# First H of a graph network and iterated feed-forward kernel written straight into PSUM, with VectorE's opening work spread over ScalarE and GpSimd

### What does this kernel compute?

```python
# adj: (64, 128, 128) relation ids 0..4; x: (64, 128, 128)
def gnn(x, relation, weight, bias):          # R = 4 relations
    masks = (relation[None] == rel_ids[:, None, None, None])
    h = einsum('rbnm,bmd->rbnd', masks, x)
    return einsum('rbnd,rdo->bno', h, weight) + bias
def step(h):                                 # repeated 30 times
    h = h + 0.01 * tanh(h)
    h = h * sigmoid(h)
    h = layernorm(h, ln_w, ln_b)
    return einsum('bsc,dc->bsd', h, W) + b
x1  = x + gnn(layernorm(x), adj, ...)
out = x1 + scan(step, layernorm(x1), 30 steps)
```

### Which lines change?

The first H of graphs 0 to 3 is computed by ScalarE, of 4 to 7 by VectorE; those in `IN_PSUM` go straight into PSUM, whose columns TensorE has opened before with a matmul of zeros (`open_columns`), and the six copies of H by TensorE are gone. The low part of duo 3 and the first two operations of the roots of duos 2 and 3 go from VectorE to GpSimd. VectorE's masks of the last piece are put between its root steps, and step 0 takes the order of all steps.

```diff
@@ opening constants
+OPEN_ORDER = (0, 1, 2, 3, 6, 7)
...
@@ -345,10 +348,28 @@
             pool.wait_ge(hi_ready[3], 1)
             for j in range(PER_WAVE):
                 with_bias(j)
+            pool.wait_ge(xn_ready[3], 1)
+            nc.gpsimd.tensor_tensor(part[:, 1, 3], xn[:, 3], part[:, 0, 3], ALU.subtract).then_inc(lo_ready[3], 1)
             nc.gpsimd.tensor_tensor(fw_w[:], fw_sb[:], lnw_row, ALU.mult).then_inc(fw_scaled, 1)
+            with_bias(2)
             nc.gpsimd.tensor_tensor(fw_b[:], fw_sb[:], lnb_row, ALU.mult).then_inc(fw_scaled, 1)
-            for j in range(PER_WAVE, DUOS):
-                with_bias(j)
+            with_bias(3)
+
+            def first_root_start(j):
+
+                w, at = divmod(j, PER_WAVE)
+                of_duo = blocks(factors[:, w, at * DUO * BLOCK:(at + 1) * DUO * BLOCK])
+                pool.wait_ge(root_op[w], root_ops(w, 0))
+                pool.wait_ge(stats_ready[j], 2)
+                v = st[:, j].rearrange("p (g k) -> p g k", k=3)[:, :, 2]
+                nc.gpsimd.tensor_scalar(of_duo[:, :, V_AT:V_AT + 3 * DEGREE:3],
+                                        v.unsqueeze(2).to_broadcast([P, DUO, DEGREE]), P * EPS, 1.0, ALU.add,
+                                        ALU.mult).then_inc(duo_root[j], 1)
+                pool.wait_ge(duo_root[j], 1)
+                y = of_duo[:, :, Y_AT - 1:Y_AT - 1 + 3 * (DEGREE + 1)].rearrange("p g (a b) -> p g a b", b=3)
+                bits = of_duo[:, :, V_AT].unsqueeze(2).unsqueeze(3).to_broadcast([P, DUO, DEGREE + 1, 2])
+                nc.gpsimd.tensor_scalar(y[:, :, :, 1:3].bitcast(I32), bits.bitcast(I32), -0.5, MAGIC, ALU.mult,
+                                        ALU.add).then_inc(duo_root[j], 1)
 
             def with_b_raw(j):
                 pool.wait_ge(x1_ready[j], 1)
@@ -366,6 +387,8 @@
             pool.wait_ge(w_mean_step, 2)
             nc.gpsimd.tensor_scalar(w_cent[:], fw_w[:], w_mean[:, 0:1], HSCALE, ALU.subtract, ALU.mult).then_inc(
                 w_cent_ready, 1)
+            first_root_start(2)
+            first_root_start(3)
             pool.wait_ge(bt_copied, 1)
             nc.gpsimd.tensor_tensor(b_raw[:], bt_sb[:], fb_row, ALU.add).then_inc(b_raw_ready, 1)
             pool.wait_ge(b_raw_ready, 1)
@@ -440,6 +463,14 @@
             for g in range(H_BANKS, GRAPHS):
                 copy_h(g)
 
+            def first_h(g):
+
+                j, e = divmod(g, DUO)
+                act.wait_ge(first_shift, 1)
+                act.wait_ge(opened, OPEN_ORDER.index(g) + 1)
+                nc.scalar.activation(u_ps[g], x1[:, j, e], ACT.Identity, bias=mean_r[:, 0, g:g + 1],
+                                     scale=root_of(g)).then_inc(h_ready[g], 1)
+
             def turned_weights():
                 act.wait_ge(w_turned, 1)
                 nc.scalar.copy(w_eff[:], wt_ps).then_inc(w_eff_ready, 1)
@@ -454,13 +485,13 @@
             def h_of(i, g):
 
                 j, e = divmod(g, DUO)
-                return u_ps[g] if g in IN_PSUM and i > 0 else H[:, j, e]
+                return u_ps[g] if g in IN_PSUM else H[:, j, e]
 
             def tanh(i, j):
 
                 for e in range(DUO):
                     wait_h(i, j * DUO + e)
-                source = gt_of_duo[j] if j * DUO in IN_PSUM and i > 0 else H[:, j]
+                source = gt_of_duo[j] if j * DUO in IN_PSUM else H[:, j]
                 nc.scalar.activation(T[:, j], source, ACT.Tanh, scale=1.0 / HSCALE).then_inc(tanh_ready[j * DUO], 1)
 
             def tanh_of_graph(i, g):
@@ -494,14 +525,21 @@
                 act.wait_ge(group_op[GROUP_OF[j]], ROOT_OPS * (i + 1))
                 nc.scalar.activation(V[:, j, e], result_ps[g], ACT.Copy, scale=root_of(g)).then_inc(scaled[g], 1)
 
+            first_h(1)
+            first_h(0)
             tanh_of_graph(0, 1)
             for i in range(STEPS):
                 tanh_of_graph(i, 0)
+                if i == 0:
+                    first_h(2)
                 tanh_of_graph(i, 2)
                 if i == 0:
+                    first_h(3)
+                    tanh_of_graph(0, 3)
                     turned_weights()
                 silu_of_graph(i, 1)
-                tanh_of_graph(i, 3)
+                if i > 0:
+                    tanh_of_graph(i, 3)
                 tanh(i, 2)
                 tanh_of_graph(i, 6)
                 silu_of_graph(i, 0)
@@ -636,11 +674,16 @@
             low(1)
             x_stats(2)
             x_stats(3)
-            root_steps(0, 1, 0, 2)
+            root_step(0, 1, 0)
+            masks(2, (0,))
+            root_step(0, 1, 1)
+            masks(2, (1,))
+            root_step(0, 1, 2)
+            masks(2, (2,))
             shift(2)
             shift(3)
+            masks(2, (3,))
             high(2)
-            masks(2, range(R))
             high(3)
             low(2)
 
@@ -656,41 +699,44 @@
 
             def first_h(g):
                 j, e = divmod(g, DUO)
-                if j < PER_WAVE:
-                    wait_root(1, 0)
-                else:
-                    wait_duo_root(j)
-                ts(H[:, j, e], x1[:, j, e], mean_of(g), root_of(g), ALU.subtract, ALU.mult).then_inc(h_ready[g], 1)
+                wait_duo_root(j)
+                if g in IN_PSUM:
+                    dve.wait_ge(opened, OPEN_ORDER.index(g) + 1)
+                ts(u_ps[g] if g in IN_PSUM else H[:, j, e], x1[:, j, e], mean_of(g), root_of(g), ALU.subtract,
+                   ALU.mult).then_inc(h_ready[g], 1)
+
+            def first_scan(j):
+
+                w, at = divmod(j, PER_WAVE)
+                columns = slice(at * DUO * BLOCK, (at + 1) * DUO * BLOCK)
+                dve.wait_ge(duo_root[j], 2)
+                nc.vector.tensor_tensor_scan(root[:, w, columns], factors[:, w, columns], coefs[:, factor_of(1), columns],
+                                             0.0, ALU.mult, ALU.add).then_inc(duo_root[j], 1)
 
             add_gnn(0)
-            low(3)
             x1_stats(0)
             add_gnn(1)
             x1_stats(1)
-            dve.wait_ge(fw_scaled, 2)
             root_step(1, 0, 0)
+            dve.wait_ge(fw_scaled, 1)
             nc.vector.reduce_sum(w_mean[:], fw_w[:], AX.X).then_inc(w_mean_step, 1)
             root_step(1, 0, 1)
-            nc.vector.reduce_sum(b_sum[:], fw_b[:], AX.X)
-            root_step(1, 0, 2)
             dve.wait_ge(w_mean_step, 1)
             ts(w_mean[:], w_mean[:], 1.0 / P, None, ALU.mult).then_inc(w_mean_step, 1)
+            root_step(1, 0, 2)
+            wait_root(1, 0)
+            stt(out=mean_r[:, 0], in0=moment(0, 1), scalar=-1.0, in1=blocks(root[:, 0])[:, :, ROOT_AT], op0=ALU.mult,
+                op1=ALU.mult).then_inc(first_shift, 1)
             add_gnn(2)
-            first_h(1)
-            first_h(0)
             x1_stats(2)
-            first_h(2)
-            duo_root_step(1, 2, 0)
-            first_h(3)
-            duo_root_step(1, 2, 1)
+            dve.wait_ge(fw_scaled, 2)
+            nc.vector.reduce_sum(b_sum[:], fw_b[:], AX.X).then_inc(w_mean_step, 1)
+            first_scan(2)
+            first_h(4)
+            first_h(5)
             add_gnn(3)
-            duo_root_step(1, 2, 2)
             x1_stats(3)
-            first_h(4)
-            duo_root_step(1, 3, 0)
-            first_h(5)
-            duo_root_step(1, 3, 1)
-            duo_root_step(1, 3, 2)
+            first_scan(3)
             first_h(6)
             first_h(7)
 
@@ -804,21 +850,26 @@
             for c in range(PARTS):
                 gather(6, c)
                 gather(7, c)
-            for g in range(H_BANKS, GRAPHS):
+            no_bits = zeros[:].bitcast(F16)[:, 0:P]
+
+            def open_columns(g):
+
+                nc.tensor.matmul(u_ps[g], no_bits, no_bits, start=True, stop=True).then_inc(opened, 1)
+
+            weigh(4)
+            pe.wait_ge(x1_ready[0], 1)
+            pe.wait_ge(x1_ready[1], 1)
+            pe.wait_ge(h_copied, 6)
+            for g in (0, 1, 2, 3):
+                open_columns(g)
+            for g in (5, 6, 7):
                 weigh(g)
 
             pe.wait_ge(w_cent_ready, 1)
+            pe.wait_ge(w_mean_step, 3)
             pe.wait_ge(ident_ready, 1)
             nc.tensor.transpose(wt_ps, w_cent[:], ident[:])
             nc.tensor.transpose(bt_ps, b_sum[:].to_broadcast([P, P]), ident[:]).then_inc(w_turned, 1)
-
-            def first_h_plus_tanh(g):
-
-                j, e = divmod(g, DUO)
-                pe.wait_ge(h_ready[g], 1)
-                nc.tensor.matmul(u_ps[g], ident[:], H[:, j, e], start=True, stop=False)
-                pe.wait_ge(tanh_ready[g], 1)
-                nc.tensor.matmul(u_ps[g], ident[:], T[:, j, e], start=False, stop=True).then_inc(sum_ready[g], 1)
 
             def plus_tanh(i, g):
 
@@ -844,25 +895,23 @@
                 nc.tensor.matmul(result_ps[g], g_t[:, j, e], w_eff[:], start=False, stop=True,
```

(30 more changed lines are left out.)

### What did one profiled run look like?

How to read it: one execution, slowest core, us unless ns; L and a number is a source line. 1 busy time by engine, 2 the same in 40 slices (tenths; PEclk the granted TensorE clock), 3 DMA queues, 4 the chain that set the end, 5 groups by cost and what they waited for, 6 DMA issues and landing times.

```text
span 153.4 us, 4249 instructions; the slowest of 8 cores (152.7 to 153.4 us)
## 1 busy us (share of the span) xinstructions
PE 147.5 (96%) x1212; PEld 139.0 (91%) x1212; DVE 143.8 (94%) x520; ACT 136.3 (89%) x533; POOL 62.7 (41%) x253
## 2 busy tenths in 40 slices
PE   7979999999999999999999999999999999999990
PEld 7857989999999999999999999999999999999990
DVE  1798999999999999999999999999999999999992
ACT  4395479999999999999999999999999999999980
POOL 4005625655543343444343344444434334344430
PEclk9999999999999999999999999999999999999999
DMA  6710000000000000000000000000000000000003
GB/s 130 241 56 4 2 0 2 2 4 0 0 2 4 2 0 4 0 2 0 4 4 0 0 6 0 0 0 6 0 2 0 4 0 0 2 9 0 0 0 137
DMA packets 1607, 2.43 MB, mean 16 GB/s; under 512 B 176, under 2 KB 816, under 8 KB 1584
## 3 DMA queue, kind: packets, MB, share of 16 engines
q1 hardware_dynamic: 1152, 1.64, 3.1%
q10 hardware_dynamic: 432, 0.52, 1.7%
HBM read 1.64 MB, written 0.52 MB: 14 GB/s over the span
## 4 chain that ended last, share of the span: by engine, by line
PE 80%; DVE 10%; DMA 4%; issue 2%; ACT 1%; POOL 0%; SPq 0%; DVEq 0%; POOLq 0%
PE ps L844 35%; PE ps L827 25%; PE ps L833 15%; PE ps L838 4%; DMA x_in<-in_x 4%; DVE st L528 2%; DVE H L663 1%; DVE part L606 1%; DVE o_sb L727 1%; DVE x L651 1%; DVE mask L619 1%; POOL xg L339 0%; PE ps L819 0%; DVE root L568 0%; DVE factors L542 0%
## 5 line engine op out<-in xcount | busy, mean ns | idle before, releaser
L844 PE MATMUL ps<-w_eff,g_t 128*128 128x128 f32 x480 | 70.7, 280 | 0.0
L844 PEld LDWEIGHTS ps<-w_eff,g_t 128*128 128x128 f32 x480 | 60.5, 191 | 1.8
L827 PE MATMUL ps<-T,ident 128*128 128x128 f32 x348 | 56.2, 279 | 0.0
L727 DVE SCALAR_TENSOR_TENSOR ps<-ps,root,b_row 128x128 f32<-128x128 f32 x174 | 54.8, 345 | 0.1
L528 DVE BATCH_NORM_STATS2 st<-G 128x6 f32<-128x256 f32 x120 | 48.7, 427 | 1.1
L827 PEld LDWEIGHTS ps<-T,ident 128*128 128x128 f32 x348 | 47.8, 191 | 0.7
L470 ACT ACTIVATE T<-ps 128x128 f32<-128x128 f32 x174 | 44.7, 275 | 0.0
L382 POOL TENSOR_SCALAR factors<-st 128x8 f32<-128x8 f32 (+1 forms) x90 | 19.9, 221 | 54.4 <-DVE st L528 52.0
L488 ACT COPY g_t<-ps 128x256 f32<-128x256 f32 x120 | 41.7, 382 | 0.0
L833 PE MATMUL ps<-ident,G 128*128 128x128 f32 x180 | 33.6, 290 | 0.0
L479 ACT ACTIVATE G<-ps 128x256 f32<-128x256 f32 x60 | 23.4, 391 | 0.0
(11 more groups left out here) (61 smaller groups left out, 96.4 us busy)
## 6 DMA issues: line engine op xcount, KB each, us to landing
out<-o_sb SPq DMA_DIRECT2D x2, 256.0 KB, 2.3
adj_in<-in_adj ACTq DMA_DIRECT2D x2, 128.0 KB, 4.3
x_in<-in_x SPq DMA_DIRECT2D x2, 128.0 KB, 4.1
x_in<-in_x SPq DMA_DIRECT2D x1, 256.0 KB, 6.3
adj_in<-in_adj ACTq DMA_DIRECT2D x1, 256.0 KB, 6.4
gw_sb<-in_L_gnn_weight SPq DMA_DIRECT2D x1, 256.0 KB, 6.6
rows<-in_vectors SPq DMA_DIRECT2D x1, 256.0 KB, 6.0
fw_sb<-in_L_ffn_W SPq DMA_DIRECT2D x1, 64.0 KB, 6.5
```

What stands on the lines that cost most here:

```text
L727: done = stt(out=into, in0=result_ps[g], scalar=root_of(g), in1=x1b[:, j, e] if final else b_row[:], op0=ALU.mult, op1=ALU.add)
L827: nc.tensor.matmul(u_ps[g], ident[:], T[:, j, e], start=False, stop=True, skip_group_check=True).then_inc(sum_ready[g], 1)
L844: nc.tensor.matmul(result_ps[g], g_t[:, j, e], w_eff[:], start=False, stop=True, skip_group_check=True).then_inc(product_ready[g], 1)
```

### How long did it take before?

| what | value |
|---|---|
| time, median of 2 runs | 155.59 us (155.32 to 155.87) |
| the profiled execution's own time | 155.17 us |
| its span, slowest core | 153.4 us (cores 152.7 to 153.4) |
| granted TensorE clock, by core | 0.995 to 1.0 |
| TensorE busy | 147.5 us (96%) |
| VectorE busy | 143.8 us (94%) |
| ScalarE busy | 136.3 us (89%) |
| GpSimd busy | 62.7 us (41%) |

### Faster or slower?

New time over old: 1.013, so slower.

The changed kernel takes 157.52 us (median; 156.98 to 158.75), the kernel before in the same comparison 155.38 us: a ratio of 1.013, 95% interval 1.0093 to 1.0168. It is about 2 us slower. Ratios and counts of core records leave out executions in a slower state that both the kernel before and the changed one show at times (one of 12 of the changed kernel), three of which, with the copies still in the kernel, also have a core at a mean clock of 0.989.

A forecast was written before the change was run, and what follows sets the result against it. The opening's chain through x1 of the last duo was the bound: H of graph 6 at 21.3 against 21.24 us, lost copies returning 0.1 to 0.3 us. Net about -0.3 to +0.1 us gave 155.4 us, range 154.7 to 156.0 us.

The forecast's parts named there:

- The end moves by as much as VectorE's way into these statistics moves: Opening, step 0: the kernel's end shifts as much as VectorE's path to the first statistics, at 22.13 us before.
- VectorE will no longer be what holds x1 of the last duo back: Opening, VectorE's list: work taken off, including two H operations of about 0.3 us, leaves x1 waiting on TensorE's weighing instead.
- TensorE's two lost copies give back 0.1 to 0.3 us: Step 0, TensorE: two dropped copies of H, 0.22 us each, partly lay ahead of its transposes; gain 0.1 to 0.3 us.
- The weighing 0.45 us later behind the low part on GpSimd and the four opening matmuls: Opening, TensorE: duo 3's low part ends 0.2 us later, opening matmuls add 0.25 us; x1 at about 19.5 us.
- From x1 of the last duo to the H of graph 6 over GpSimd, about as long as before: Opening: add and statistics 0.85 us, GpSimd way 0.74 us, scan 0.21 us; H at 21.3 us against 21.24 us.
- The rival, that a late GpSimd makes every engine wait 1 us (156.6 us): Opening: GpSimd's low part and root start, slowed beside VectorE, delay every engine 1 us; 156.6 us, no separate chance given.

### Why was the prediction wrong?

The main cause of the 2 us: in step 0 TensorE stands still for 1.65 us, waiting for the tanh of graph 6, and behind this the granted clock falls to its lower level on most cores. On a core that kept its clock step 1's first statistics came 17.13 us after its first weighing, on the seven that lost it 18.49 to 18.90 us. With six matmuls of zeros in the stand-still no core lost its clock and the kernel took 155.89 us instead of 157.52 us, a ratio of 1.004 to the kernel before instead of 1.013. The clock is thus 1.4 (by the ratios) to 1.6 us (by the times) of the loss. The filling works through the clock: in a kernel which had kept its clock without it (x1 of the last duo moved ahead), four matmuls of zeros left step 1's statistics where they were, at +16.5 to +16.7 us from the first weighing. The longer chain is the rest: 0.54 us by the times (155.89 against 155.35 us of the kernel before in that comparison), 0.70 us by the statistics (17.13 us against 16.43 us).

The records of the clock: cores of one execution, with the same instruction list, are granted 1.00 and 0.57 in the same 4 us, 23 to 27 us, and 37 against 19 matmuls pass. 0.57 is a mean over a stretch most of which ran at half rate (0.50 from 23.3 to 26.6 us), 1.2 instead of 2.4 GHz. The Trainium skill, "TensorE: Matmul & The Clock Gate", Part 1 on the HAM clock gate, states that the throttled state is the default and activity of TensorE releases it, and its table of states has half rate for an idle and full rate for a busy TensorE; by that rule a filling of matmuls should keep the clock, and the run with the filling agrees (1.00 in the same window).

The steps of the prediction, one by one:

- **"The end moves by as much as VectorE's way into these statistics moves", those being the first of step 0: this step failed.** On core 4 these statistics came 0.78 us later than before (+12.84 against +12.06 us), but those of step 1 came 2.07 us later (+18.50 against +16.43 us). The sum had no term for what happens to TensorE between the two.
- **"VectorE will no longer be what holds x1 of the last duo back": this step failed.** The reasoning counted what left VectorE's list and not the order of what stayed. The changed list has that addition behind the scan of duo 2, which waits 0.49 us for GpSimd, and behind two H operations. So x1 began 0.67 us after the weighing had ended (20.05 against 19.38 us), where the sum let it follow at once, and it came 0.84 us late instead of 0.15 us. With the addition moved ahead of the scan it began 0.10 us after the weighing, the H of graph 6 came at +11.38 instead of +11.95 us from the first weighing, and the kernel took 155.81 us. Alone this step would have left the time inside the range.
- **"TensorE's two lost copies give back 0.1 to 0.3 us": this step failed, and it is the dear one.** At the full clock they gave back 0.08 us: from the H of graph 6 to step 1's first statistics it takes 5.18 us without them (11.95 to 17.13 us) and 5.26 us with them (11.17 to 16.43 us, and 11.92 to 17.18 us with x1 made late in the kernel before). The copy of graph 6 ran while TensorE had only the tanh of that graph to wait for, and without it the stand-still grew from 0.35 to 1.65 us. Of these 1.30 us, 0.78 us are the later H of graph 6, 0.38 us come because TensorE's first work behind that H is now the sum with its tanh and no longer the copy, and 0.14 us because TensorE was through with the work ahead of it sooner (+11.08 against +11.22 us). With the copies in place and the same lateness (H of graph 6 at +11.92 us) the stand-still was 1.11 us, the clock stayed whole, and the ratio was 1.003. The sum priced matmuls at the full clock throughout; the loss of the clock was a term that it left out.
- **The weighing 0.45 us later behind the low part on GpSimd and the four opening matmuls: nearly right.** It ended 9.38 to 9.61 us after the first weighing against 9.03 to 9.11 us, about 0.35 us later. The low part was 0.07 us late on core 2 and not 0.2 us; the opening matmuls took 0.28 us, where 0.25 us was the estimate. The sum then put x1 at 19.5 us; its own terms, 19.17 us for the end of the weighing before and 0.45 us, give 19.6 us.
- **From x1 of the last duo to the H of graph 6 over GpSimd, about as long as before: right, and so were its terms.** 1.83 us (20.05 to 21.88 us) against 1.89 us before and 1.80 us in the sum; the way over GpSimd was 0.69 us of it against 0.74 us. With both root starts back on VectorE it took 1.70 us, and the H of graph 6 came 0.3 us sooner.
- **The rival, that a late GpSimd makes every engine wait 1 us (156.6 us)**, named a part of it. The H of graph 6 was 0.78 us late, but GpSimd's root starts made only 0.3 us of this and its low part 0.07 us; VectorE's order made more (0.57 us came back with x1 moved ahead), and the rival did not see that waiting would cost TensorE its clock.

The range of 154.7 to 156.0 us was one for chains at the full clock. The run with the stand-still filled, at 155.89 us, would have lain in it.

Open: why some cores keep the clock through the same 1.65 us, and how much of the stand-still it takes to lose it; only the filling was varied by itself. Also open is the small rest with x1 moved ahead: the run without the filling had 1.006 (1.0023 to 1.0099), the one with it 1.0016 (0.9978 to 1.0053), and the intervals do not part them.

### What carries over to other kernels?

When a change moves work off an engine, walk the new list of every engine in order, and price the first operation that now stands behind a wait for another engine: here an addition which TensorE had ready 0.67 us earlier. Taking work from TensorE where it is about to wait gives almost nothing (0.08 us here), and it can cost the clock of what follows, so look in the trace for how long it will stand still and read the granted clock of each core behind it. If such a stand-still can't be closed, a few matmuls into unused columns are a cheap test and a cheap cure: 1.50 us of them brought 1.4 to 1.6 us.

### What was not expected of the hardware?

The loss of the clock is uneven between equal cores, and of the kernels here only the changed one had it often:

| kernel | longest stand-still of TensorE in step 0, us | core records with a mean clock below 0.99 |
|---|---|---|
| before | 0.35 | 2 of 192 |
| before, x1 of the last duo late | 1.11 | 0 of 32 |
| changed, x1 ahead of the scan | 1.20 | 1 of 56 |
| changed, x1 ahead of the scan, stand-still filled | 0.31 | 1 of 80 |
| changed, root starts on VectorE | 1.47 | 0 of 48 |
| changed | 1.65 | 50 of 88 |
| changed, stand-still filled | 0.32 | 0 of 32 |

The few low records of the other kernels have no trace, so nothing shows where their clock fell.

In the profiled execution of the changed kernel the clock falls at another moment on each of the seven cores, 0.1 to 1.3 us after TensorE has taken up work again, but costs each the same: the missing part of the grant adds up to 1.7 us of full clock. Counted from the H of graph 6, so that the cores' own delays drop out, step 1's statistics come 1.4 to 1.6 us later than on the core that kept its clock (6.62 to 6.81 us against 5.18 us), nearly as much as the stand-still itself. It comes at the worst place, where TensorE has just become the engine that everyone waits for. The cores often fall in pairs: of the 44 pairs of cores 0 and 1, 2 and 3, 4 and 5, 6 and 7 in 11 executions, 36 have both low or neither. Matmuls of zeros were enough to keep the clock up.
